# The softmax matrix of an attention kernel is turned by VectorE and two trips over DRAM instead of TensorE's transposes

## The chip, the cores and the metric

The kernel runs on one core of a Trainium2 chip. The metric is the device time of one execution in microseconds (us): the median over the runs, and beside it the span of one execution that the hardware profiler recorded. Engines are named as in the profile: PE is TensorE, DVE VectorE, ACT ScalarE, POOL GpSimd and SP SyncE, which here only issues transfers.

## The reference

For each of 64 sequences of 128 tokens a cross-attention with 16 heads of 128 runs over a context of 128 rows, and then a mixture of experts (8 experts, two for each token). All values are float32.

```python
h = layernorm(x)                                  # x: 64 x 128 x 512
q = rmsnorm((h @ Wq).reshape(B, Sq, 16, 128), gq)
k = rmsnorm((ctx @ Wk).reshape(B, Skv, 16, 128), gk)
v = (ctx @ Wv).reshape(B, Skv, 16, 128)           # ctx: 64 x 128 x 256
attn = softmax(einsum('bqhd,bkhd->bhqk', q, k) / sqrt(128))
x = x + einsum('bhqk,bkhd->bqhd', attn, v).reshape(B, Sq, 2048) @ Wo
x = x + moe(layernorm(x), router_w, w1, w2)       # top 2 of 8, SiLU gate
```

## The kernel before, in words

The attention runs in two passes of 8 heads each, and after them the experts run. A pass goes over 128 units. A unit is one sequence and four heads (a "quad"), so that an even and an odd unit make up one sequence, which the texts call a pair. Each engine has its own program, `unit(u, it, n)`, written out by hand in a fixed order, and the engines meet at semaphores. A loop body holds four units, `n` from 0 to 3. Work on quad `u` is spread over several units: in unit `u` its K, V and Q are made; the scores S follow in unit `u + 2`; the softmax (P) in the same unit; and the product with V (O) and the output product (Y) in unit `u + 3`. All large products take a high and a low part of each operand, three matmuls of 512 columns for each pair of blocks (`three`, L660 to L662).

The order on PE within a unit is K, O, S, V, Q, Y, and at the end the four transposes of P (L753, `ps_pt`). ACT then copies the transposed P from PSUM (L862, `pT`), and O of the next unit reads it. In pass 1 every odd unit also holds four transposes of the input (L674, `ps_qt`). In pass 2 VectorE also does the second layernorm, the router's products (`logits_of`, L921), the choice of experts (`choose`) and the entries of the lists (`enter`).

Q and K are turned in another way. VectorE transposes 32x32 blocks (`turn`, L1001), SP sends the blocks to a scratch tensor in DRAM (`send`, L552), waits for the landing, and fetches them back with four transfers that put each block in its place (`fetch`, L560). ACT packs the fetched Q (L805, `qT`). SP's order in an even unit is: send Q of the unit before, fetch K of the unit before, five loads and stores of the sequence (`xT`, `x`, `c`, `res`, or in pass 2 `xn_rows`), fetch Q, send K. In an odd unit one store stands in the place of the five. The fetch of K waits for the landing of K's send at the end of SP's unit before. In unit 1 of a pass SP also loads the later weights, between the fetch of K and the fetch of Q.

VectorE's order within a unit is: turn of Q of the unit before, (pass 2: `choose`, or three `logits_of`), the norm's mean squares (L878, waits for ACT's squares of K), the maximum of the scores and the bias `sbias` (L1023, L1025), the low part of O (L1030), the rest of the norm, the reciprocal of the softmax sum, the turn of K (waits for ACT's scaled K, L843, which comes behind ACT's exponentials, L834), and at the end of an even unit the addition of the residual to Y (L1078, `x_rows`), which waits for PE's Y of that same unit. POOL scales P (L1112).

Of the kernel before, what the change touches and what calls it, by code (L numbers as in the profile page):

```python
# [93 lines left out]
def build(nc, x, ctxT, Wq, Wk, Wv, Wo, gq, gk, router_w, w1T, w2T, out):  # L94
# [26 lines left out]
    q_moved, k_moved = (nc.dram_tensor(f"{n}_moved", (2, P, 512), F32).ap() for n in "qk")  # L121
# [4 lines left out]
    with ExitStack() as keep:  # L126
# [46 lines left out]
        with ExitStack() as att:  # L173
# [54 lines left out]
            p_sb, pT = sb("p_sb", [P, 512]), sb("pT", [P, 512])  # L228
# [154 lines left out]
            def attention_pass(ctx, pass_, route):  # L383
# [16 lines left out]
                DRAIN = 7 if route else 4  # L400
# [37 lines left out]
                def sems(names):  # L438
                    return [sem(n) for n in names.split()]

                ps_q, ps_k, ps_v, ps_qt, ps_s, ps_pt, ps_o, ps_y = (
                    ctx.enter_context(nc.psum_tensor(f"{n}_{pass_}", [P, 512], F32))
                    for n in ("ps_q", "ps_k", "ps_v", "ps_qt", "ps_s", "ps_pt", "ps_o", "ps_y"))
# [4 lines left out]
                if first_pass:  # L448
# [4 lines left out]
                k_mm, v_mm, q_mm, s_mm, pt_mm, o_mm, wo_mm = sems("k_mm v_mm q_mm s_mm pt_mm o_mm wo_mm")  # L453

                k_sq, q_sq, v_out, rs_ln, rs_guess, exp_done, pt_out, o_hi = sems(
                    "k_sq q_sq v_out rs_ln rs_guess exp_done pt_out o_hi")

                k_turned, q_turned, q_packed = sems("k_turned q_turned q_packed")
                q_sent, k_sent = sems("q_sent k_sent")
                q_here, k_here = (sems(f"{n}0 {n}1") for n in ("q_here", "k_here"))  # L460
# [15 lines left out]
                c_hi, c_split, p_scaled = sems("c_hi c_split p_scaled")  # L476
# [24 lines left out]
                def roots(u):  # L501

                    return there(u) or there(u, 4 if route else 1)

                def to_last(u):
                    return min(u, NU) if isinstance(u, int) else u

# [3 lines left out]
                def _(sp):  # L511
# [14 lines left out]
                    def load_c(q):  # L526
                        wait(sp, c_split, q.b - 1)
# [20 lines left out]

                    def send(m, blocks, turned, moved, sent):

                        wait(sp, turned, m.u + 1)
                        sp.dma_start(moved[m.s], blocks[:, m.s, :, :, :].rearrange("p j a b -> p (j a b)")  # L552
                                     ).then_inc(sent, 16)
# [39 lines left out]
                    def unit(u, it, n):  # L593
                        here = n // 2
                        if there(u, 1):
                            send(Quad(it, n - 1), q_blocks, q_turned, q_moved, q_sent)
                            fetch(Quad(it, n - 1), k_moved, k_sent, kT, k_here)
                        if isinstance(u, int) and u == 1:
# [9 lines left out]
                        if n % 2 == 0:  # L608
# [9 lines left out]
                            if seq(it, here - 1).there:  # L618
                                load_res(seq(it, here - 1))
                            if route and seq(it, here - 3).there:  # L620
                                store_n(seq(it, here - 3))
                        elif seq(it, here - 2).there:
                            store(seq(it, here - 2))
                        if there(u, 1):
                            fetch(Quad(it, n - 1), q_moved, q_sent, q_parts, q_here)
                        if there(u):
                            send(Quad(it, n), k_blocks, k_turned, k_moved, k_sent)
# [26 lines left out]
                def _(pe):  # L654
# [31 lines left out]
                    def unit(u, it, n):  # L686
# [3 lines left out]
                        if there(u):  # L690

                            wait(pe, c_split, here.b + 1)
# [4 lines left out]
                        if there(u, 3):  # L697

                            wait(pe, pt_out, u - 2)
                            wait(pe, v_out, u - 2)  # L700
                            wait(pe, o_lo, u - 3)
                            four(lambda c: pe.matmul(ps_o[:, c], v_sb[:, (n - 3) % VB, c], pT[:, c],  # L702
                                                     start=True, stop=True)).then_inc(o_mm, 1)
# [19 lines left out]
                        if route and j == 1 and there(u, 7):  # L723

                            routed = seq(it, n // 2 - 3)
# [15 lines left out]
                        if there(u, 3):  # L741

                            if isinstance(u, int) and u == 3:
                                pe.wait_ge(w_lo, len(pieces))
                            wait(pe, o_lo, u - 2)
                            if j == 1:
                                wait(pe, y_added, seq(it, n // 2 - 1).b)
                            out_product(1 - j, range(4)).then_inc(wo_mm, 1)
                        if there(u, 2):

                            wait(pe, p_scaled, u - 1)
                            wait(pe, pt_out, u - 2)
                            four(lambda c: pe.transpose(ps_pt[:, c], p_sb[:, c], ident[:, :])).then_inc(pt_mm, 1)  # L753
# [8 lines left out]
                def _(act):  # L762
# [35 lines left out]
                    def unit(u, it, n):  # L798
                        j, ahead = n % 2, seq(it, n // 2 + 1)
                        if there(u, 2):  # L800
# [5 lines left out]
                                                 scale=gqk[:, 2:3]).then_inc(q_packed, 1)  # L806
                        if there(u):
# [3 lines left out]
                        if there(u, 3):  # L811
                            wait(act, o_mm, u - 2)
# [586 lines left out]
```

## Time and profile before

| what | value |
|---|---|
| median of three runs | 3814.88 us (3812.15 to 19154.24) |
| profiled execution, own time | 3813.6 us |
| its span | 3811.9 us |
| pass 1, steady stretch | 237 to 1371 us |
| pass 2, steady stretch | 1677 to 2811 us |
| experts | from about 2881 us to the end |
| DMA, mean over the span | 163 GB/s |

The span is read by stretches, because the engines' shares over the whole span mix two passes and the experts. The busy time of PE counts overlapping matmuls, so the distance from one matmul's start to that of the next is the better reading of what PE needs.

### The profile page before, as it was taken

Reading aid. Unit: us, or ns where it says so; the run is one execution under the profiler, and the core shown is the slowest. Engines: PE = TensorE matmul, PEld = TensorE weight load, DVE = VectorE, ACT = ScalarE, POOL = GpSimd, SP = SyncE. Lnnn points to the kernel's source line nnn. Section 1 sums busy time; section 2 is a strip of 40 time slices with the busy share of each in tenths; the row PEclk is TensorE's granted clock in tenths of the full one; section 3 lists DMA queues with packets and bytes.
Section 4 is the critical chain, followed back from the end, with each engine's and each line's share of the span. In section 5 each row is a group of like instructions: output and inputs, shape, how many; then the busy total and the mean of one; then the engine's idle time right before and its main releaser. Section 6 shows DMA issues by size and latency. Waiting matters only on the chain. (4 is left out here: it accounts for less than half of the span.)

```text
span 3811.9 us, 83734 instructions
## 1 busy us (share of the span) xinstructions
PE 3667.9 (96%) x20132; PEld 3175.4 (83%) x20133; DVE 2245.5 (59%) x7065; ACT 2254.6 (59%) x9436; POOL 1102.9 (29%) x1054
## 2 busy tenths in 40 slices
PE   7999999999999988999999999999987999999999
PEld 5888888888888866788888888888876999999998
DVE  5555555555555545788888888888884333333333
ACT  6777777777777766667777677677761222222222
POOL 2222222222222211323323333333223333333333
PEclk9999999999999999999999999999998999999999
DMA  6566565656566555555555555555554545555443
GB/s 211 187 193 195 184 192 189 198 185 195 182 200 191 188 179 186 176 169 170 181 171 175 178 173 172 176 176 176 176 186 127 131 87 119 122 119 114 83 73 54
DMA packets 600210, 623.15 MB, mean 163 GB/s; under 512 B 88399, under 2 KB 395599, under 8 KB 600016
## 3 DMA queue, kind: packets, MB, share of 16 engines
q1 hardware_dynamic: 546368, 554.95, 46.3%
q0 software_dynamic: 34336, 67.28, 9.6%
q10 hardware_dynamic: 19440, 0.15, 0.3%
q8 instruction: 29, 0.48, 0.1%
q14 instruction: 37, 0.30, 0.0%
HBM read 336.99 MB, written 288.76 MB: 164 GB/s over the span
## 5 line engine op out<-in xcount | busy, mean ns | idle before, releaser
L1112 POOL TENSOR_TENSOR p_sb<-p_sb,rden 128x512 f32<-128x512 f32 x256 | 267.0, 1043 | 2015.9 <-DVE rden L1051 2015.9
L834 ACT ACTIVATE p_sb<-ps_s,sbias,sscale 128x128 f32<-128x128 f32 x1024 | 455.6, 455 | 180.1 <-DVE sbias L1025 180.1
L862 ACT ACTIVATE pT<-ps_pt 128x512 f32<-128x512 f32 x256 | 153.1, 598 | 451.3 <-PE ps_pt L753 451.3
L660 PE MATMUL ps_q<-slots,xT_h 128*128 128x512 f32 x1024 | 411.6, 402 | 0.4 <-DVE xT_l L914 0.4
L660 PE MATMUL ps_y<-slots 128*128 128x512 f32 x1024 | 399.0, 390 | 9.5 <-DVE slots L1030 9.5
L661 PE MATMUL ps_q<-slots,xT_h 128*128 128x512 f32 x1024 | 400.0, 391 | 0.0
L662 PE MATMUL ps_q<-slots,xT_l 128*128 128x512 f32 x1024 | 399.9, 391 | 0.0
L662 PE MATMUL ps_y<-slots 128*128 128x512 f32 x1024 | 399.5, 390 | 0.0
L661 PE MATMUL ps_y<-slots 128*128 128x512 f32 x1024 | 398.4, 389 | 0.0
L1221 POOL DMA_INDIRECT out<-yw,meta x135 | 213.1, 1578 | 477.8 <-DVE yw L1282 431.3
L921 DVE SCALAR_TENSOR_TENSOR ln_room<-x_rows,w_raw 128x512 f32<-128x512 f32 x512 | 339.2, 690 | 2.4
L711 PE MATMUL ps_s<-kT,qT 128*128 128x128 f32 x2048 | 279.3, 280 | 58.1 <-ACT qT L805 57.9
L711 PEld LDWEIGHTS ps_s<-kT,qT 128*128 128x128 f32 x2048 | 251.6, 193 | 68.3 <-ACT qT L805 67.7
L843 ACT ACTIVATE k_sb<-ps_k,rs 128x128 f32<-128x128 f32 x1024 | 294.0, 385 | 5.4 <-DVE rs L887 5.4
L782 ACT ACTIVATE junk_act<-ps_k 128x128 f32<-128x128 f32 x1024 | 268.0, 276 | 41.3 <-PE ps_k L662 41.0
L1291 DVE TENSOR_TENSOR hid<-ps_u,sg 128x352 f32<-128x352 f32 x135 | 70.8, 525 | 373.3 <-issue 330.6
L702 PEld LDWEIGHTS ps_o<-pT,v_sb 128*128 128x128 f32 x2048 | 267.2, 191 | 26.7 <-ACT pT L862 6.2
L782 ACT ACTIVATE junk_act<-ps_q 128x128 f32<-128x128 f32 x1024 | 279.6, 325 | 4.5 <-PE ps_q L662 4.5
L702 PE MATMUL ps_o<-pT,v_sb 128*128 128x128 f32 x2048 | 270.3, 275 | 4.1 <-ACT pT L862 4.1
L1001 DVE STREAM_TRANSPOSE k_blocks<-k_sb 128x512 f32<-128x512 f32 x256 | 180.3, 704 | 137.7 <-ACT k_sb L843 137.7
L782 ACT ACTIVATION_READ_ACCUMULATOR junk_act<-ps_q 128x1 f32 x1024 | 252.9, 257 | 0.0
L660 PE MATMUL ps_k<-slots,cT_h 128*128 128x512 f32 x512 | 225.2, 440 | 19.9 <-POOL slots L1098 9.6
(170 smaller groups left out, 9716.9 us busy)
## 6 DMA issues: line engine op xcount, KB each, us to landing
k_moved<-k_blocks SPq DMA_DIRECT2D x256, 256.0 KB, 2.1
q_moved<-q_blocks SPq DMA_DIRECT2D x256, 256.0 KB, 2.1
kT<-k_moved SPq DMA_DIRECT2D x1024, 64.0 KB, 2.0
q_parts<-q_moved SPq DMA_DIRECT2D x1024, 64.0 KB, 2.6
slots<-w_parts SPq DMA_DIRECT2D x64, 352.0 KB
ln_room<-in_x SPq DMA_DIRECT2D x64, 256.0 KB, 2.9
c_in<-in_ctxT SPq DMA_DIRECT2D x128, 128.0 KB, 3.5
xT_parts<-xT_h SPq DMA_DIRECT2D x64, 256.0 KB, 2.5
```

The lines of the kernel that those rows point to most:

```text
L660: pe.matmul(out_, a_h, b_h, start=start and i == 0, stop=False)
L661: pe.matmul(out_, a_h, b_l, start=False, stop=False)
L662: mm = pe.matmul(out_, a_l, b_h, start=False, stop=stop and i == len(terms) - 1)
L702: four(lambda c: pe.matmul(ps_o[:, c], v_sb[:, (n - 3) % VB, c], pT[:, c], start=True, stop=True)).then_inc(o_mm, 1)
L711: mm = pe.matmul(ps_s[:, h * P:(h + 1) * P].rearrange("p (i r) -> p i r", i=4), qT[:, h, :, :].rearrange("p i r -> p (i r)"), kT[:, m.s, : ...
L782: ins = nc.scalar.activation(junk_act[:, at + h, :], ps[:, h * P:(h + 1) * P], ACT.Square, accum_out=ss[:, at + h:at + h + 1])
L834: ins = nc.scalar.activation(p_sb[:, c], ps_s[:, c], ACT.Exp, bias=sbias[:, h:h + 1], scale=sscale[:, n % 2, h:h + 1], accum_out=den[:, h: ...
L843: ins = nc.scalar.activation(k_sb[:, c], ps_k[:, c], ACT.Copy, scale=rs[:, h:h + 1])
L921: ins = nc.vector.scalar_tensor_tensor(out=junk_dve[:, e % 4, :], in0=xn2[:, q.s, :], scalar=1.0, in1=rw_b[:, e, :], op0=ALU.mult, op1=ALU ...
L1001: return nc.vector.transpose(blocks, rows.rearrange("p (h j c) -> p h j c", h=4, j=4))
L1112: nc.gpsimd.tensor_tensor(heads4(p_sb[:, :]), heads4(p_sb[:, :]), over_heads(rden[:, :]), ALU.mult).then_inc(p_scaled, 1)
L1221: pool.indirect_dma_start(out=out[:, :], out_offset=bass.IndirectOffsetOnAxis(ap=meta[:, n, 0:1], axis=0), in_=yw[:, n % ROWS_IN, :], in_o ...
```

## The change

P is no longer transposed on PE. VectorE turns the 32x32 blocks of the scaled P at the start of the unit after the softmax; ACT sends the blocks to DRAM and SP fetches them back into a double-buffered `pT`. O and Y of a quad therefore run four units behind instead of three, and everything that follows Y (the residual, the second layernorm, the routing, the stores) runs two units later. The send of Q moves from SP's queue to ACT's, where the sends of P and Q stand between the packing of Q and the squares of K. SP fetches K, Q and P directly one after another and only then issues the sequence's loads and stores. The addition of the residual moves on VectorE from the end of an even unit to the place behind the turn of Q in a later even unit. PE's transposes of P and ACT's copy of them are gone. The loops write out three iterations ahead of the loop instead of two, and a pass drains over two more units.

```diff
-    with eng.Fori(2, n - 1) as i:
+    body(2)
+    with eng.Fori(3, n - 1) as i:
...
-            p_sb, pT = sb("p_sb", [P, 512]), sb("pT", [P, 512])
+            p_sb, p_blocks, pT = sb("p_sb", [P, 512]), sb("p_blocks", [P, 4, 4, 32]), sb("pT", [P, 2, 4, 4, 32])
...
-                DRAIN = 7 if route else 4
+                DRAIN = 9 if route else 6
...
+                def send(eng, m, blocks, turned, moved, sent):
+
+                    wait(eng, turned, m.u + 1)
+                    eng.dma_start(moved[m.s], blocks.rearrange("p j a b -> p (j a b)")).then_inc(sent, 16)
...
                     def unit(u, it, n):
                         here = n // 2
                         if there(u, 1):
-                            send(Quad(it, n - 1), q_blocks, q_turned, q_moved, q_sent)
                             fetch(Quad(it, n - 1), k_moved, k_sent, kT, k_here)
+                            fetch(Quad(it, n - 1), q_moved, q_sent, q_parts, q_here)
+                        if there(u, 3):
+                            fetch(Quad(it, n - 3), p_moved, p_sent, pT, p_here)
...
-                        if there(u, 1):
-                            fetch(Quad(it, n - 1), q_moved, q_sent, q_parts, q_here)
...
-                        if there(u, 3):
+                        if there(u, 4):
+
+                            m = Quad(it, n - 4)
+                            wait(pe, p_here[m.s], (m.before + 1) * 64)
+                            wait(pe, v_out, u - 3)
+                            wait(pe, o_lo, u - 4)
...
-                        if there(u, 2):
-
-                            wait(pe, p_scaled, u - 1)
-                            wait(pe, pt_out, u - 2)
-                            four(lambda c: pe.transpose(ps_pt[:, c], p_sb[:, c], ident[:, :])).then_inc(pt_mm, 1)
+                            wait(pe, o_lo, u - 3)
+                            if j == 0:
+                                wait(pe, y_added, seq(it, n // 2 - 2).b)
+                            out_product(j, range(4)).then_inc(wo_mm, 1)
...
+                        if there(u, 3):
+                            send(act, Quad(it, n - 3), p_blocks, p_turned, p_moved, p_sent)
+                        if there(u, 1):
+                            m = Quad(it, n - 1)
+                            send(act, m, q_blocks[:, m.s, :, :, :], q_turned, q_moved, q_sent)
                         if there(u):
                             wait(act, k_mm, u + 1)
...
-                        if there(u, 2):
-                            wait(act, pt_mm, u - 1)
-                            wait(act, o_mm, u - 2)
-                            nc.scalar.activation(pT[:, :], ps_pt[:, :], ACT.Copy).then_inc(pt_out, 1)
...
+                        if there(u, 3):
+
+                            wait(dve, p_scaled, u - 2)
+                            wait(dve, p_sent, (u - 3) * 16)
+                            nc.vector.transpose(p_blocks.rearrange("p j h r -> p h j r"),
+                                                p_sb.rearrange("p (h j c) -> p h j c", h=4, j=4)).then_inc(p_turned, 1)
...
+                        if j == 0 and there(u, 6):
+
+                            q = seq(it, n // 2 - 3)
+                            dve.wait_ge(wo_mm, u - 4)
```

How the instructions move is seen at three places. The first is PE in the loop of pass 1, at the border of two units: the last matmuls of Y, and the first of the next unit's K. Before:

```order
L660 MATMUL ps_y<-slots 128x512
L661 MATMUL ps_y<-slots 128x512
L662 MATMUL ps_y<-slots 128x512
L753 MATMUL ps_pt<-ident,p_sb 128x128 x4
L58 REGISTER_ALU
L660 MATMUL ps_k<-slots,cT_h 128x512
L661 MATMUL ps_k<-slots,cT_h 128x512
```

and now:

```order
L661 MATMUL ps_y<-slots 128x512
L662 MATMUL ps_y<-slots 128x512
L663 MATMUL ps_y<-slots 128x512
L58 REGISTER_ALU
L661 MATMUL ps_k<-slots,cT_h 128x512
L662 MATMUL ps_k<-slots,cT_h 128x512
```

The four transposes of P have left PE, and K follows Y directly.

The second place is VectorE at the start of an even unit in the loop of pass 2 (`q_blocks` and `p_blocks` take the turned blocks, L921 are three of the router's products). Before:

```order
L58 ISA
L1001 STREAM_TRANSPOSE q_blocks<-ps_q 128x4x4x32
L919 ISA
L921 SCALAR_TENSOR_TENSOR ln_room,logits<-x_rows,w_raw 128x512 x3
L58 REGISTER_ALU
L878 TENSOR_SCALAR nwt<-ss 128x10
```

and now:

```order
L58 ISA
L1010 STREAM_TRANSPOSE p_blocks<-p_sb 128x4x4x32
L58 REGISTER_ALU
L1002 STREAM_TRANSPOSE q_blocks<-ps_q 128x4x4x32
L1021 REGISTER_ALU
L1022 ISA
L58 ISA
L1026 TENSOR_TENSOR x_rows<-ps_y,res_in 128x512
L920 ISA
L922 SCALAR_TENSOR_TENSOR ln_room,logits<-x_rows,w_raw 128x512 x3
L58 REGISTER_ALU
L879 TENSOR_SCALAR nwt<-ss 128x10
```

The turn of P is new and stands ahead of the turn of Q, in every unit; the addition of the residual (L1026, before L1078 at the unit's end) now stands ahead of the router's products.

The third place is SP's queue in an odd unit of pass 2 (`kT`, `q_parts` and `pT` are the fetches). Before:

```order
L552 DMA q_moved<-q_blocks 128x512
L58 REGISTER_ALU
L560 DMA kT<-k_moved 32x4x128 x4
L543 ISA
L543 DMA out<-x_rows 128x512
L560 DMA q_parts<-q_moved 32x4x128 x4
L58 REGISTER_ALU
L552 DMA k_moved<-k_blocks 128x512
```

and now:

```order
L58 REGISTER_ALU
L560 DMA kT<-k_moved 32x4x128 x4
L560 DMA q_parts<-q_moved 32x4x128 x4
L58 ISA
L560 DMA pT<-p_moved 32x4x128 x4
L549 ISA
L549 DMA out<-x_rows 128x512
L58 REGISTER_ALU
L512 DMA k_moved<-k_blocks 128x512
```

The send of Q has left SP's queue, four transfers for P have come into it, and nothing of another kind stands between the send of K at one unit's end and the fetch of K any more.

## Rows read from the trace of the kernel before

**Rows 1.** The page, parts 1, 2 and 5: busy time; tenths in 40 slices; groups.

```profile
PE 3667.9 (96%) x20132; PEld 3175.4 (83%) x20133; DVE 2245.5 (59%) x7065; ACT 2254.6 (59%) x9436; POOL 1102.9 (29%) x1054
...
DVE  5555555555555545788888888888884333333333
...
L862 ACT ACTIVATE pT<-ps_pt 128x512 f32<-128x512 f32 x256 | 153.1, 598 | 451.3 <-PE ps_pt L753 451.3
```

**Rows 2.** Windows: stretch, length, busy PE, PEld, DVE, ACT, POOL, PEclk, DMA share, GB/s.

```profile
237.00:1371.00 1134.00, 1133.80 (x6154) 968.90 (x6153) 576.83 (x1640) 839.14 (x3658) 257.49 (x265) 1.00 0.61 191
...
1677.00:2811.00 1134.00, 1106.71 (x5932) 931.04 (x5931) 935.69 (x3488) 802.81 (x3589) 348.84 (x363) 1.00 0.55 175
2811.00:2881.00 70.00, 38.74 (x216) 30.83 (x214) 56.80 (x250) 26.07 (x104) 18.50 (x16) 0.85 0.46 148
2881.00:3811.00 930.00, 913.94 (x5400) 847.41 (x5400) 348.99 (x675) 218.40 (x541) 354.52 (x270) 0.99 0.51 105
```

**Rows 3.** Timeline of PE in pass 1: start, duration, instruction; transposes of P and input.

```profile
706.89 0.60 PE L753 MATMUL ps_pt<-ident,p_sb 128*128 128x128 f32 x4
...
717.33 0.60 PE L753 MATMUL ps_pt<-ident,p_sb 128*128 128x128 f32 x4
...
722.33 0.60 PE L674 MATMUL ps_qt<-ident,ln_room 128*128 128x128 f32 x4
...
728.26 0.60 PE L753 MATMUL ps_pt<-ident,p_sb 128*128 128x128 f32 x4
```

**Rows 4.** Waits of VectorE, 1677 to 2810: who waited for whom, us, times, longest.

```profile
DVE k_blocks L1001 <- ACT k_sb L843: 60.8, 104, 0.9
DVE x_rows L1078 <- PE ps_y L662: 44.3, 52, 1.2
DVE nwt L878 <- ACT junk_act L782: 16.6, 26, 1.2
DVE q_blocks L1001 <- DVE token L975: 15.1, 26, 0.6
DVE smax L1023 <- PE ps_s L711: 9.0, 27, 0.5
DVE nwt L878 <- DVE rt L946: 6.5, 25, 0.3
```

**Rows 5.** Waits of the other engines in the same stretch.

```profile
ACT qT L805 <- DMA q_parts<-q_moved: 63.7, 44, 2.5
...
PE ps_s L711 <- ACT qT L805: 27.1, 32, 1.6
```

**Rows 6.** Timeline of VectorE in pass 2: the turn of K and its successor.

```profile
2033.37 0.71 DVE L1001 STREAM_TRANSPOSE k_blocks<-k_sb 128x512 f32<-128x512 f32 x1 [0.88 <-ACT k_sb L843]
2034.00 0.65 DVE L921 SCALAR_TENSOR_TENSOR ln_room<-x_rows,w_raw 128x512 f32<-128x512 f32 x1
```

**Rows 7.** Timeline of SP's queue, an even unit of pass 1: fetches, first load.

```profile
729.65 1.80 SPq L560 DMA_DIRECT2D kT<-k_moved  x4
731.66 0.36 SPq L539 DMA_DIRECT2D xT_parts<-xT_h  x1
...
734.36 1.85 SPq L560 DMA_DIRECT2D q_parts<-q_moved  x4
```

**Rows 8.** Issues and landing: 300 to 1370 (two, median); 716 to 717 (one); extremes.

```profile
k_moved<-k_blocks SPq DMA_DIRECT2D x101, 256.0 KB, 2.1
...
q_parts<-q_moved SPq DMA_DIRECT2D x400, 64.0 KB, 2.5
...
k_moved<-k_blocks SPq DMA_DIRECT2D x1, 256.0 KB, 3.3
...
DMA to landing us min/median/max: 2.0/2.1/4.3
```

**Rows 9.** ACT's only transfers so far, in the experts: ns min/median/max.

```profile
L1245 ACTq DMA_DIRECT2D meta<-lists x135: 344/345/421, 2878.4 to 3767.7; - x135
```

**Rows 10.** Timeline of PE while pass 1 fills: the first scores.

```profile
45.81 1.43 PE L711 MATMUL ps_s<-kT,qT 128*128 128x128 f32 x5 [9.38 <-ACT qT L805]
```

More of the change, by code:

```diff
@@ L617, in unit @@
                                 load_c(seq(it, here + 2))
[L618 to L623, printed above, removed]
-                        if there(u, 1):
-                            fetch(Quad(it, n - 1), q_moved, q_sent, q_parts, q_here)
+                            if seq(it, here - 2).there:
+                                load_res(seq(it, here - 2))
+                            if route and seq(it, here - 4).there:
+                                store_n(seq(it, here - 4))
+                        elif seq(it, here - 3).there:
+                            store(seq(it, here - 3))
                         if there(u):
-                            send(Quad(it, n), k_blocks, k_turned, k_moved, k_sent)
+                            m = Quad(it, n)
+                            send(sp, m, k_blocks[:, m.s, :, :, :], k_turned, k_moved, k_sent)
                         if n == 3 and there(u):
@@ L690, in unit @@
                         if there(u):
-                            wait(pe, c_split, here.b + 1)
+                            wait(pe, c_step, (here.b + 1) * 2)
                             weights(u, UP_TO_K)
@@ L696, in unit @@
                                                for c in range(NCC)], True, True).then_inc(k_mm, 1)
-                        if there(u, 3):
-                            wait(pe, pt_out, u - 2)
[L700 to L703, printed above, removed]
+                        if there(u, 4):
[3 more added lines that the diff above has]
+                            wait(pe, o_lo, u - 4)
+                            for h in range(4):
+                                c = slice(h * P, (h + 1) * P)
+                                mm = pe.matmul(ps_o[:, c].rearrange("p (i r) -> p i r", i=4), v_sb[:, (n - 4) % VB, c],
+                                               pT[:, m.s, :, h, :], start=True, stop=True)
+                            mm.then_inc(o_mm, 1)
                         if there(u, 2):
@@ L823, in unit @@
                                 wait(act, ln1_step, ahead.b * LN + VARIANCE)
-                            if route and j == 1 and there(u, 5):
-                                wait(act, ln2_step, seq(it, n // 2 - 2).b * LN + VARIANCE)
+                            if route and j == 1 and there(u, 7):
+                                wait(act, ln2_step, seq(it, n // 2 - 3).b * LN + VARIANCE)
                             rsqrt_guess(rs0[:, :], ln_ss[:, :], ss[:, :], rs_ln, rs_guess, u)
@@ L849, in unit @@
                             xt_out(ahead)
-                        if route and j == 1 and there(u, 7):
-                            wait(act, gap_done, seq(it, n // 2 - 3).b + 1)
+                        if route and j == 1 and there(u, 9):
+                            wait(act, gap_done, seq(it, n // 2 - 4).b + 1)
                             nc.scalar.activation(pair_w[:, 1:2], pair_w[:, 0:1], ACT.Exp, scale=-1.0
@@ L1107, in unit @@
                         if there(u, 2):
-                            if route and j == 0 and there(u, 8):
+                            if route and j == 0 and there(u, 10):
                                 pool.wait_ge(route_step, (routed.b + 1) * ROUTE)
```

115 lines of the change are left out of this document (52 added, 63 removed).

## The prediction, made before the changed kernel ran

> **What bounds the kernel now.** I read the stretches first [rows 2]. In pass 1 PE has work in 1133.80 of 1134 us and VectorE in 577: PE sets the pace. In pass 2 PE's modelled share is still 98%, but VectorE is busy for 936 of 1134 us, and its share falls back with the experts [rows 1, 2], which the change doesn't touch. Then the border between units in pass 1 [rows 3]: an even unit takes 717.33 - 706.89 = 10.44 us, an odd one 728.26 - 717.33 = 10.93, a pair 21.37. The two differ by one thing, the four transposes of the input that only the odd unit holds. So a group of four transposes costs PE 0.49 us of its time, less than its duration of 0.60, since it overlaps its neighbours. Last I read the waits of pass 2 [rows 4]. The stretch holds 104 turns of K, so 52 pairs of 1133/52 = 21.80 us. VectorE's six waits sum to 152.3 us, 2.93 a pair; 18.87 us a pair are work.
>
> **Pass 1.** Removed from PE: one group of transposes in each unit, 2 x 0.49 = 0.98 a pair. PE alone would need 21.37 - 0.98 = 20.39. ACT loses a copy of 0.60 us [rows 1] and gains two sends. The only ACT transfers in the trace take its queue for 0.345 us [rows 9], so the two are bounded by 0.69 and, at twice that, 1.4; ACT is busy for 839 of 1134 us and the waits that it gains end in VectorE's turns, which stand at its unit's start. A turn takes VectorE 2034.00 - 2033.37 = 0.63 us [rows 6], twice a pair; half of VectorE is idle in this pass, and that is the cover. If POOL's scaled P were late, the turn of Q behind it would be late as well, and PE's next Q with it, but Q comes in the middle of PE's unit.
>
> What is not covered is SP's queue, which every transfer of K, Q and P passes, in a closed loop: send K, wait for its landing, fetch K, Q and P, issue the loads, send the next K. One fetch takes 1.85 us, with the step to a load 731.66 - 729.65 = 2.01; the five loads take 734.36 - 731.66 = 2.70 [rows 7], so one store some 0.54. An even unit needs 1.85 + 1.85 + 2.01 + 2.70 = 8.41, an odd one 5.71 + 0.54 = 6.25, and with 0.1 us to wake each time a pair takes 14.86 us plus the two landings. A send lands after 2.1 us in the median, and after 3.3 where it stands behind loads, as the send of K will at the end of each even unit [rows 8]. That makes 14.86 + 2.1 + 3.3 = 20.3, as long as PE's own loop.
>
> The landings won't stay so short. P adds 256 KB out and 256 KB back to a unit which now moves 191 GB/s x 10.69 us = 2.04 MB; with it the DMA share, 0.61 [rows 2], becomes 0.61 x 1.26 x 1.03 = 0.79, an estimate by bytes. I take 2.3 and 3.5, thus 20.7 for a pair. Bounds: 20.39 (PE alone) and 21.5 (both landings at 3.3). The pass has 64 pairs, of which I count 62: 62 x (20.7 - 21.37) = **-41.5 us**, from -61 to +8.
>
> Sends of P and Q leave from ACT while SP issues without pause, and both find the same busy engines. The Trainium skill (DMA: Bandwidth & Descriptors, Issuing engines are not separate DMA queues) says that transfers started by several engines end on the same 16 DMA engines, interleaved, so that a second issuer saves issue time only. By that rule no landing gets shorter through ACT's queue, and all are as those behind loads; this is the second rival.
>
> **Pass 2.** PE's 0.98 a pair is hidden here, because VectorE takes its place. Of VectorE's waits, those for ACT's scaled K (60.8 / 52 = 1.17 a pair) stay: between the bias and the turn of K nothing is moved, and ACT's exponentials take as long. Those that VectorE's own earlier instruction ends (15.1 and 6.5 us, 0.42 a pair) stay as well. The wait for Y (0.85 a pair) goes, since the residual is now added behind the turn of Q, when PE's Y of the unit before has ended. The wait for the scores (0.17) goes with PE's stall ahead of the scores, 27.1 us, behind which stands ACT's wait for the fetched Q, 63.7 us [rows 5]: Q is now sent at once by ACT and fetched ahead of the loads. That leaves 18.87 + 1.17 + 0.42 = 20.46, to which two turns of P add 1.26: 21.72. One wait is replaced: the mean squares wait for ACT's squares of K (16.6 us, 0.32 a pair, [rows 4]), and ACT now puts two sends ahead of these squares. In the even unit the added residual and three router products cover that; in the odd unit `choose` covers most. I take 0.2 a pair, between nothing and 1.0 (today's 0.32 and both sends at 0.345). Thus 21.92 for 21.80: 62 x 0.12 = **+7 us**, from -5 to +57.
>
> First the rows: in pass 1 the turn replaces 0.49 us of a saturated PE by 0.63 us of an idle half of VectorE, in pass 2 by 0.63 us of the engine that sets the pace. The Trainium skill (VectorE: DVE Perf Modes, Rules for kernel authors) gives a full 128x128 transpose to TensorE where PSUM will do as its destination. In pass 2 the rows agree with it; if it held in pass 1 too, the 41.5 us would be lost and the sum would be 3827, which I count with the second rival.
>
> **Ends of the passes.** When a pass drains, nothing covers P's way: turn 0.63, landing 2.1, four fetches 1.85, their landing 2.5 [rows 6 to 8], together 7.1, for 0.60 of transposes and 0.60 of copy [rows 1, 3]: +5.9, for two passes **+12 us**. The tail's PE clock is 0.85 already [rows 2]. When a pass fills, PE stands 9.38 us at the first scores [rows 10], because the first Q's fetch is queued behind the load of the late weights. The fetch now stands ahead of them, but the second K's send still stands behind them, so most of the stall should turn up one unit later; I take -3 a pass, **-6 us**, between 0 and -19.
>
> **Sum.** The profiled execution took 3813.6 us (its span 3811.9, the median of the runs 3814.88, so the three can be taken as one). 3813.6 - 41.5 + 7 + 12 - 6 = **3785 us**, 0.8% less. Its own range is 3755 to 3810. Differences under 2%, some 76 us, are what a measurement of this kernel can hardly tell from no change.
>
> **Rivals.**
>
> 1. *VectorE doesn't set pass 2's pace (0.12).* If the turns of P fell into the 1.17 us in which VectorE waits for ACT, a pair would take 18.87 + 0.42 + 1.26 = 20.55, next to PE's 21.80 - 0.52 - 0.98 = 20.3: 62 x (20.55 - 21.92) = -85 from the forecast, **3700 us**. For it: PE has the time, and ACT waits too. Against it: the turn stands at the unit's start, the wait in its middle.
> 2. *Every landing is slow (0.18).* With 3.3 us for each send of K a pair takes 14.86 + 6.6 = 21.5 in pass 1 and pass 2 stays at 21.92: 3813.6 + 8 + 7 + 12 - 6 = **3835 us**. For it: the share of 0.79, and that SP now issues three fetches without a gap. Against it: at 0.61 the median is still 2.1, the shortest 2.0 [rows 8]. The Trainium skill's rule on issuing engines, named above, points the same way.
> 3. *Slower: SP's queue sets the pace of both passes (0.08).* The loop 14.86 + L1 + L2 passes today's pair in pass 1 when the landings sum to over 6.5 us, and in pass 2 to over 6.9. At 3.8 each, between the 3.3 behind loads and the longest, 4.3 [rows 8], it is 22.5: 62 x (1.1 + 0.7) = +112, with the ends +6, **3930 us**. The place is SP's wait for the landing of K.
> 4. *ACT's sends hold up the squares of K (0.09).* At the bound of 1.0 a pair pass 2 takes 22.7: +56, and the sum 3813.6 - 41.5 + 56 + 6 = **3834 us**.
>
> That the change doesn't do what it says is no rival: PE's program holds no transposes of P any more.
>
> **How the numbers follow.** The forecast has 0.53, the rivals 0.12, 0.18, 0.08 and 0.09. The range reaches from 3720, between the forecast's good end and rival 1, to 3840, which takes in rivals 2 and 4; outside lie most of rival 1 and rival 3, together just under 0.2. Faster by over 2% (under 3739) are rival 1 and the forecast's tail: 0.15. Slower by over 2% is rival 3: 0.08. Within 2%: 0.77.
>
> **What would show it.** Pass 1: a pair of 20.4 to 20.9 us, and SP's waits for the landing of K among its largest. A PE without gaps there would show that PE still sets the pace; gaps ahead of the scores or of O, that SP does. Pass 2: a pair of 21.7 to 22.1 us, VectorE over 90% busy, its wait for scaled K unchanged at about 1.2 a pair, the one for Y gone, PE waiting for VectorE ahead of Y or of the routing's matmul, and almost no wait of ACT for fetched Q. Landings: 2.1 to 3.5 us. I am wrong if pass 2's pair falls below 21.2, if landings rise over 4 us, or if a send on ACT takes much more than 0.35 us.

## The result and the profile after

The changed kernel takes 4161.36 us (median of 4 runs, 4155.74 to 4169.09) where the kernel before takes 3813.52 in the same session: a ratio of 1.0916, 95% interval [1.0893, 1.0939], from which one run of the kernel before that took 19154.24 us is left out. It is 9% slower; the forecast was 3785 us and its range ended at 3840. The profiled span is 4158.4 us against 3811.9, so 346.5 us have to be found.

First the units. A unit's time is read from PE's first matmul for K: of unit 20 and of unit 126 in pass 1, of unit 150 and of unit 254 in pass 2. The timeline of PE after (start, duration, instruction), those four:

```profile
254.32 0.39 PE L661 MATMUL ps_k<-slots,cT_h 128*128 128x512 f32 x1
...
1503.84 0.39 PE L661 MATMUL ps_k<-slots,cT_h 128*128 128x512 f32 x1
...
1841.48 0.39 PE L661 MATMUL ps_k<-slots,cT_h 128*128 128x512 f32 x1
...
3122.63 0.39 PE L661 MATMUL ps_k<-slots,cT_h 128*128 128x512 f32 x1
```

1249.52 us for 106 units is 11.79 a unit, 23.58 a pair (before: 10.69 and 21.39); 1281.15 for 104 is 12.32 and 24.64 (before: 10.90 and 21.80). Between the same marks of the kernel before lie 1133.52 and 1133.68 us. So pass 1 lost 116.0 us and pass 2 147.5 in these stretches, the time up to unit 20 17.2, the border of the passes with its slow units 31.4, and the tail 34.5: together 346.5.

PE did get what it was promised. Where nothing holds it, a unit of after takes PE 9.96 or 10.44 us in pass 1 (10.44 and 10.93 in [rows 3]): the transposes' 0.49 is gone. But PE now stands ahead of O. The timeline of PE after, the last matmul of K and the next instruction (in brackets: idle before, and who ended it), and O's row on the page (count | busy, mean ns | idle before, and what ended most of it):

```profile
704.30 0.39 PE L663 MATMUL ps_k<-slots 128*128 128x512 f32 x1
707.62 1.55 PE L706 MATMUL ps_o<-pT,v_sb 128*128 128x128 f32 x8 [2.93 <-DMA pT<-p_moved]
```

```profile
L706 PE MATMUL ps_o<-pT,v_sb 128*128 128x128 f32 x2048 | 331.0, 312 | 352.1 <-DMA pT<-p_moved 351.6
```

The windows after, columns as in [rows 2], one from each pass; PE was full in the first of them before:

```profile
300.00:1300.00 1000.00, 909.87 (x4583) 762.94 (x4582) 512.29 (x1401) 631.81 (x2838) 207.46 (x213) 0.97 0.68 218
1700.00:2700.00 1000.00, 879.19 (x4296) 732.01 (x4295) 768.98 (x2791) 587.41 (x2712) 272.64 (x284) 0.94 0.65 197
```

No engine is full. VectorE has work in 769 of 1000 us in pass 2, where I had seen it over 90% busy. What is full is a queue. The waits of SP's queue over the span, first of after, then of before:

```profile
SPq L560 <- DMA k_moved<-k_blocks: 804.9, 206, 10.3
...
SPq L512 <- DVE k_blocks L1002: 6.3, 5, 2.6
```

```profile
SPq L552 <- DVE q_blocks L1001: 613.6, 225, 7.7
SPq L552 <- DVE k_blocks L1001: 344.5, 163, 4.1
...
SPq L560 <- DMA k_moved<-k_blocks: 39.3, 43, 5.4
```

Before, SP stood idle until VectorE had turned something: the queue was ahead of the work. After, K is practically always turned when SP comes to it, and SP's one large wait in the passes is for the landing of the send that it issued itself just before. That is a queue that sets the pace. The timeline of SP in pass 2 after, one pair:

```profile
2097.75 1.75 SPq L560 DMA_DIRECT2D kT<-k_moved  x4
2099.54 1.85 SPq L560 DMA_DIRECT2D q_parts<-q_moved  x4
2101.44 1.86 SPq L560 DMA_DIRECT2D pT<-p_moved  x4
2103.60 0.36 SPq L530 DMA_DIRECT2D xT_h<-xT_parts  x1
...
2106.28 0.78 SPq L512 DMA_DIRECT2D k_moved<-k_blocks  x1
2112.29 1.74 SPq L560 DMA_DIRECT2D kT<-k_moved  x4
...
2118.43 0.39 SPq L512 DMA_DIRECT2D k_moved<-k_blocks  x1
2119.13 0.34 SPq L578 DMA_DIRECT2D w_parts<-ew_h  x1
2119.67 0.67 SPq L578 DMA_DIRECT2D w_parts<-ew_l  x1
2120.52 1.01 SPq L572 DMA_DIRECT2D ew_in<-in_w2T  x1
2122.15 1.75 SPq L560 DMA_DIRECT2D kT<-k_moved  x4
```

The three fetches and the five loads take 2106.28 - 2097.75 = 8.53 us, as worked out ahead (8.41). From K's send to its fetch it is then 6.01 us, and 3.72 in the next unit, where SP issues three transfers of the experts' weights meanwhile, as it does in one unit of four. Over units 150 to 254 these steps are 6.28 us in the mean in even units and 3.48 in odd ones, and from K's fetch to the next send a pair takes 14.88, for which 14.86 was forecast: 14.88 + 6.28 + 3.48 = 24.64, the measured pair. The landing rows (issue, count, KB, median us) say the same; before and after, 1700 to 2700:

```profile
k_moved<-k_blocks SPq DMA_DIRECT2D x91, 256.0 KB, 3.9
```

```profile
k_moved<-k_blocks SPq DMA_DIRECT2D x81, 256.0 KB, 5.1
p_moved<-p_blocks ACTq DMA_DIRECT2D x81, 256.0 KB, 4.5
q_moved<-q_blocks ACTq DMA_DIRECT2D x81, 256.0 KB, 5.2
```

K's sends from SP's queue and Q's from ACT's land equally late, after 5.1 and 5.2 us. The Trainium skill (DMA: Bandwidth & Descriptors, Issuing engines are not separate DMA queues) has all issuers end on the same 16 engines, and this agrees. What stands ahead of a send in its queue is another matter (e2, e3).

### The profile page after: what moved, and what is told of

Same layout as the page of the kernel before. It is cut to its first block and busy times, and to the rows that moved or that the text cites. A ratio compares the mean times of both kernels' runs of the same rounds, so it can differ in the third digit from the quotient of the medians.

```text
span 4158.4 us, 82661 instructions
## 1 busy us (share of the span) xinstructions
PE 3698.5 (89%) x19108; PEld 3169.5 (76%) x19109; DVE 2386.0 (57%) x7331; ACT 2137.7 (51%) x9184; POOL 1104.0 (27%) x1054
## 5 line engine op out<-in xcount | busy, mean ns | idle before, releaser
L706 PE MATMUL ps_o<-pT,v_sb 128*128 128x128 f32 x2048 | 331.0, 312 | 352.1 <-DMA pT<-p_moved 351.6
L706 PEld LDWEIGHTS ps_o<-pT,v_sb 128*128 128x128 f32 x2048 | 292.0, 216 | 429.8 <-DMA pT<-p_moved 287.0
L805 ACT ACTIVATE qT<-q_parts,gqk 128x512 f32<-128x512 f32 x256 | 187.8, 734 | 402.3 <-DMA q_parts<-q_moved 401.9
L1040 DVE TENSOR_REDUCE smax<-ps_s 128x4 f32<-128x512 f32 x256 | 177.0, 691 | 348.0 <-PE ps_s L716 345.6
L716 PE MATMUL ps_s<-kT,qT 128*128 128x128 f32 x2048 | 321.3, 309 | 16.6 <-ACT qT L805 16.6
L716 PEld LDWEIGHTS ps_s<-kT,qT 128*128 128x128 f32 x2048 | 300.2, 225 | 18.3 <-ACT qT L805 18.3
L819 ACT ACTIVATE slots<-ps_o 128x512 fp32r<-128x512 f32 x256 | 154.8, 605 | 222.7 <-PE ps_o L706 221.8
```

Source lines behind the costliest of these rows:

```text
L706: mm = pe.matmul(ps_o[:, c].rearrange("p (i r) -> p i r", i=4), v_sb[:, (n - 4) % VB, c], pT[:, m.s, :, h, :], start=True, stop=True)
L716: mm = pe.matmul(ps_s[:, h * P:(h + 1) * P].rearrange("p (i r) -> p i r", i=4), qT[:, h, :, :].rearrange("p i r -> p (i r)"), kT[:, m.s, : ...
```

## The experiments

Three theories stood at the start. A: SP's loop of issues and landings is the pace. B: the traffic of P's trip is. C: ACT's sends and its wait ahead of qT are. Those that came later are named with their runs. Ratios are to the kernel before on the same chip; e4, e6 and e9 were timed once, so they have no interval. "Unit" is read as above for passes 1 and 2.

**e1: Q's part of the change alone.** P stays on PE.

```diff
-   send(Quad(it, n - 1), q_blocks, q_turned, q_moved, q_sent)      # SP, at the head
    fetch(Quad(it, n - 1), k_moved, k_sent, kT, k_here)
+   fetch(Quad(it, n - 1), q_moved, q_sent, q_parts, q_here)        # was behind the loads
...
+   act.dma_start(q_moved[m.s], ...).then_inc(q_sent, 16)           # ACT, behind qT
```

> The kernel before with one part of the change alone: Q's send on ACT behind qT and Q's fetch ahead of the loads; P stays on TensorE. Theory A (SP's own loop, that is K's send, its landing, the issues of the fetches and the loads, sets the pace of both passes of the kernel after): without P's four issues the loop is 14.86 - 3.7 = 11.2 us a pair and two landings, 18.8 us even with 3.8 each, less than before's 21.39, so the bound is no longer SP and the time is before's or a little under it, 3770 to 3815 us. Theory B (the DMA engines' traffic is the bound): the bytes are before's, so again about 3814. Theory C (Q's send on ACT, in order behind qT's wait for Q's own fetch, is what makes the change slow): most of the 348 us lost shows here too, 4000 or more.

Measured 3762.37 us, ratio 0.9864 [0.9847, 0.988]; units 10.68 and 10.55. 8 us under the interval that A gave, and C falls: moving Q's send was no loss. A and B both expected about the time of before, so this run doesn't part them. The window of pass 2 shows more:

```profile
1700.00:2700.00 1000.00, 999.66 (x5407) 845.71 (x5406) 855.42 (x3178) 732.12 (x3272) 318.49 (x332) 1.00 0.57 180
```

PE is busy for 999.66 of 1000 us. So pass 2 of the kernel before was not bound by VectorE: its 21.80 a pair fell to 21.09 with VectorE's work unchanged.

**e2, e3: K's send on ACT; the loads ahead of the fetches.** Two edits that keep every byte of after.

```diff
-   send(sp, m, k_blocks[:, m.s, :, :, :], k_turned, k_moved, k_sent)
+   send(act, m, k_blocks[:, m.s, :, :, :], k_turned, k_moved, k_sent)   # e2: behind qT, one unit on
...
-   fetch K, Q, P;  loads and stores;  send K
+   loads and stores;  fetch K, Q, P;  send K                            # e3
```

> The kernel after with K's send issued by ACT (behind qT, ahead of P's and Q's sends) instead of by SP: same bytes, same fetches, one issue moved. Theory A: SP no longer waits for a landing of its own send just issued, its loop falls to 14.86 us a pair of issues and loads, and TensorE, VectorE or ACT's round (qT 0.7, sends 0.3, landing 3.8, two fetches' issues 3.6, landing 2.0 = 10.4 a unit) are the bound at 20.7 to 21.9 a pair: 3770 to 3830 us. Theory B: same traffic, so 4160 within 20. Theory C: one more send behind qT, 4160 or more.

> The kernel after with SP's loads and stores of a unit written ahead of the three fetches instead of behind them, so that they are issued while K's send lands. Theory A: 0.54 us of one landing and 2.7 us of the other are covered by issues, and the sends of K are no longer behind the loads' traffic: pair 23.6 - 3.2 = 20.4 in pass 1 and 21.4 in pass 2 if nothing else holds, then TensorE and VectorE bound it at 20.7 and 21.9, about 3790 us, 3850 at most. Theory B: the same bytes in a unit, 4160 within 30. Theory C: ACT's round is not shortened, since Q's fetch still stands behind K's: over 4050.

e2: 3911.54 us, 1.0254 [1.0237, 1.0271], units 10.60 and 11.57. e3: 3973.98 us, 1.0424 [1.0407, 1.0442], units 11.14 and 11.50. With the traffic unchanged, 250 and 187 us came back: B in its plain form falls. Neither reached what A expected. In e2, K's send from ACT's queue, ahead of P's and Q's, lands sooner: after 4.4 us in the mean in even units and 2.5 in odd ones (1700 to 2700), where after has 6.3 and 3.4. SP still waits 273 of 1000 us in pass 2, now for K's and Q's landings alike, and what holds that pass at 11.57 was not tested further. In e3, K's landing did fall, here in 1700 to 2700, against 5.1 in after:

```profile
k_moved<-k_blocks SPq DMA_DIRECT2D x88, 256.0 KB, 2.6
```

These medians mix even and odd units; the means are 4.2 and 2.1 us for 6.3 and 3.4. So about a third of the landings went when K's send no longer stood directly behind its own queue's loads. But with that order the queue runs late in pass 1 in one unit of four, where three transfers of the experts' weights and five loads follow each other ahead of K's fetch (K sent at 730.87, fetched at 737.93, timeline of SP); PE's unit is then 12.7 to 16.4 us, and most others take 9.96 to 10.6.

**e4, e6: P's trip taken out; its issues alone put back.** In both, P's weights are left out of the result. They ran on two chips, where the kernel before took 3816.2 and 3819.1 us.

```diff
-   fetch(Quad(it, n - 3), p_moved, p_sent, pT, p_here)
-   send(act, Quad(it, n - 3), p_blocks, p_turned, p_moved, p_sent)
...
+   for part in range(4):                                                # e6 alone
+       sp.dma_start(small[part * 32:part * 32 + 32, m.s:m.s + 1], gq...[0:32, :])
```

> The kernel after without P's send and P's fetch: P is still turned by VectorE, TensorE waits for that, and reads a constant pT, so the attention's weights are left out of the result. 512 KB of traffic a unit and four issues on SP are gone. Theory A: loop 11.2 + two landings, at most 18.8 a pair, so TensorE and VectorE bound it: 20.4 to 21.9 a pair, 3740 to 3800 us. Theory B: traffic back to before's, the same 3740 to 3800. Theory C (Q's send on ACT and the wait of qT): still over 4050.

> The kernel e4 (no P trip, P's weights left out of the result) with four DMAs of 32 numbers each issued by SP where P's fetch stood: SP has the issues of the kernel after again, the traffic stays that of before. Theory A: loop 14.86 a pair plus the landings that e4 showed, two of 3.4, 21.7 at least, and with the 3.7 and 5.4 of after up to 23.6: 3850 to 4160 us. Theory B: traffic as in e4, so 3744 within 20.

e4: 3743.63 us, units 10.20 and 10.80. e6: 3971.78 us, units 10.99 and 11.76. Four issues of next to no bytes in each unit cost 228 us. SP's waits in e6, 300 to 1300, are those of after again, one wait and nothing else of weight:

```profile
SPq L562 <- DMA k_moved<-k_blocks: 214.3, 69, 3.8
SPq L551 <- DVE x_rows L1031: 0.2, 1, 0.2
```

The DMA share there is 0.58, below the 0.61 of before, and the kernel is still slow. B falls for this part: SP's issues alone make 228 of the 418 us between e4 and after, without P's bytes. In e4 pass 1 goes at PE's own 20.39 a pair, the forecast's lower bound; in pass 2 PE waits for VectorE, 1700 to 2700:

```profile
PE ps_y L660 <- DVE slots L1043: 20.9, 36, 0.8
PE ps_qt L732 <- DVE mask_b L940: 16.8, 45, 1.2
```

That is 21.59 a pair, where the forecast had 21.92 for a pass 2 bound by VectorE with P's turns on it. The Trainium skill (VectorE: DVE Perf Modes, Rules for kernel authors) gives a full 128x128 transpose to TensorE where PSUM will do as its destination. In pass 2 the runs agree (10.55 with PE's transposes in e1, 10.80 with VectorE's turns and no trip in e4); in pass 1, where VectorE is half idle, they go the other way (10.68 and 10.20, and 10.30 with the trip in e14 below).

**e5: P's fetch on ACT.** All bytes of after, four issues a unit moved from SP to ACT, behind V's copy.

```diff
-   fetch(Quad(it, n - 3), p_moved, p_sent, pT, p_here)                  # SP
+   wait(act, p_sent, (m.u + 1) * 16)                                    # ACT
+   act.dma_start(pT[...], by_quadrant[part]).then_inc(p_here[m.s], 16)  # x4
```

> The kernel after with P's fetch (wait for P's landing and four issues) taken from SP and put on ACT behind V's copy: the same bytes in a unit, four issues fewer on SP, four more on ACT. Theory A (SP's issues and the landings of its own K sends are the pace): loop 14.86 - 3.7 = 11.2 us a pair and landings of 3.7 and 5.4, 20.3, so TensorE bounds pass 1 at 20.4 a pair and VectorE pass 2 at the 21.6 that e4 showed: 3745 to 3800 us. Theory B (what counts is the traffic of P's trip, which e4 took out together with the issues): the traffic is back, so 4160 within 30. Theory C (ACT's round): four issues more on ACT, 4200 or more.

Measured 3861.02 us, 1.0112 [1.0095, 1.0129]; units 10.57 and 11.21. 300 of the 418 us between after and e4 come back with the bytes in place, and 117 stay: A's interval was missed by 61 us. Whether these 117 are P's traffic, as B has it, or ACT's four issues and its wait for P's landing, this run can't tell. Issues on SP alone cost 228 us (e6), the trip without them 117 (e5), and both together 418; the remaining 73 arise only where both meet, as one would expect of a loop of issues and landings.

**e9: Q's part undone, P's kept.**

```diff
+   send(sp, Quad(it, n - 1), q_blocks[...], q_turned, q_moved, q_sent)  # SP, at the head
    fetch(Quad(it, n - 1), k_moved, k_sent, kT, k_here)
-   fetch(Quad(it, n - 1), q_moved, q_sent, q_parts, q_here)             # now behind the loads
```

> The kernel after with Q's part undone: SP sends Q at the head of the unit and fetches it behind the loads, as in the kernel before; P goes over DRAM as in after. Theory A: SP's issues are 14.86 + 0.9 = 15.7 us a pair, and two landings of K of 3.7 to 5.4 less Q's issue that covers 0.45 of each, 23 to 25 a pair in all: 4100 to 4300 us. Theory C (Q's send on ACT behind qT is what costs): with it undone the time is back near 3785 to 3850.

Measured 4212.69 us, units 11.75 and 12.97 (23.49 and 25.93 a pair). The time lies in A's interval, but not for A's reason alone: in pass 1 K's landings sum to only 5.1 us a pair (means of even and odd units, 300 to 1300), and PE stands ahead of the scores, for qT and so for Q's fetch behind the loads, 89.9 of 1000 us in pass 1 and 144.4 in pass 2. Q's part is a gain in either company, 54 us in e1 (3816.2 to 3762.4) and 51 here (4212.7 to 4161.4), and P's part alone loses about 400, which is against C.

**e7: P over DRAM in pass 1 only.** Pass 1 as in e5, pass 2 as in e1.

> Pass 1 as in e5 (P over DRAM, its fetch issued by ACT), pass 2 as in e1 (P turned by TensorE, Q's send on ACT and Q's fetch ahead of the loads). Theory A: pass 1 goes at 10.20 a unit instead of e1's 10.68, 0.48 x 122 = 59 us less than e1's 3762, and the longer lag costs 3 to 14 in the drain: 3705 to 3720 us, under both kernels. Theory B: pass 1 stays at the 11.79 of the kernel after, 1.1 x 122 = 135 us more than e1: about 3900.

Measured 3766.26 us, 0.9862 [0.9846, 0.9879]; units 10.60 and 10.55. Better than before, but no better than e1, and A's number was missed by 46 us: pass 1 stays 0.40 a unit above e4. Was that P's traffic, at a DMA share of 0.75? Six runs with the same bytes asked.

**e8, e10, e11, e12: four orders of sends and loads.** Each changes pass 1 of e7.

```diff
    e8:   ACT: send Q; qT; send P            (e7: qT; send P; send Q)
    e10:  ACT: qT; send Q; squares; copy O; send P
    e11:  SP: loads; fetch K, Q; send K      (e7: fetch K, Q; loads; send K)
    e12:  e10 and e11
```

> The kernel e7 with, in pass 1, Q's send on ACT ahead of qT instead of behind it (a semaphore for each of the two slots), so that Q's send no longer waits for the fetch of the Q before it; issues and bytes unchanged. What is in question is the rest of pass 1: 10.60 us a unit in e7, 10.20 in e4, 0.40 x 122 = 49 us. Theory C' (ACT's round qT, Q's send, landing, fetch, qT holds it): the round is open, pass 1 falls to 10.20 to 10.35 a unit and the time to 3715 to 3740 us. Theory B' (the traffic of P's trip delays every landing, 4.1 instead of 2.9 for K): nothing about the traffic changes, 3766 within 12.

> The kernel e7 with P's send in pass 1 moved on ACT from right behind qT to behind O's copy, some 2 us later, so that Q's and P's 256 KB are not issued in the same 0.4 us; bytes and issues unchanged. Theory D (the landings are long because sends and loads are issued at the same moment): Q lands in about 3 instead of 3.6 to 4 us, qT's wait for Q's fetch (134 us) halves, pass 1 at 10.35 to 10.45 a unit: 3735 to 3750 us. Theory B' (the mean traffic makes them long): 3766 within 12. Theory C' fell with e8.

> The kernel e7 with SP's five loads and stores of a unit in pass 1 ahead of K's and Q's fetches, so that K's send stands behind fetches and not behind the loads' 1.3 MB; bytes and issues unchanged. Theory D: K lands in about 2.2 instead of 4.1 us, as it did in e3, SP's wait for it (258 us in 1000) mostly goes, pass 1 at 10.20 to 10.40: 3715 to 3745 us. Theory B': 3766 within 12, with longer landings elsewhere.

> The edits of e10 and e11 together in pass 1. Theory D: pass 1 at TensorE's own 10.20 a unit, 49 us less than e7: 3715 to 3735 us. Theory B': 3766 within 12.

e8: 3840.3 us, 1.0067 [1.0051, 1.0084], unit 11.28. e10: 3809.08, 0.9979 [0.9969, 0.9988], 11.00. e11: 3833.57, 1.0044 [1.003, 1.0058], 11.16. e12: 3833.73, 1.0043 [1.0029, 1.0058], 11.16. All four are slower than e7, against every theory. In e8, ACT's waits from 300 to 1300 say why:

```profile
ACT qT L810 <- DVE q_blocks L1014: 243.5, 88, 3.9
```

The send that was moved ahead waits for VectorE's turn of Q, and qT, which was ready, stands behind it. In e10 and e11 K's landing is 2.4 and 2.1 us where e7 has 2.6 (e7's row for 300 to 1300; 4.1, which I named, was its median over both passes), so theory D, that the simultaneous issue makes the landings long, had less to explain than I thought; PE's waits for pT ahead of O rose instead, from 15.7 us in 1000 (e7) to 51.0 and 53.9.

**e13, e14: VectorE's order, and P's send on SP.** What e7's trace showed in one odd unit, in VectorE's and ACT's timelines:

```profile
704.82 0.71 DVE L1015 STREAM_TRANSPOSE p_blocks<-p_sb 128x512 f32<-128x512 f32 x1 [0.66 <-DVE ss L902]
705.45 0.68 DVE L1007 STREAM_TRANSPOSE q_blocks<-ps_q 128x512 f32<-128x512 f32 x1
```

```profile
706.72 0.28 ACT L780 ACTIVATE junk_act<-ps_k 128x128 f32<-128x128 f32 x1 [3.03 <-DVE q_blocks L1007]
```

P's turn is first, waits for the scaled P, and holds up Q's turn; ACT's two sends wait for both turns, and the squares of K stand 3.03 us behind the sends.

```diff
    e13:  VectorE: turn Q; turn P            (e7: turn P; turn Q)
          ACT: qT; send Q; send P
    e14:  VectorE as e13;  ACT: qT; send Q
+         SP: send P; fetch K; fetch Q; loads; send K
```

> The kernel e7 with, in pass 1, VectorE's turn of Q ahead of its turn of P (which waits for GpSimd's scaled P) and on ACT Q's send ahead of P's. Theory E (the rest of pass 1's loss comes from the order on VectorE: in one odd unit of two P's scaling is late, P's turn waits, Q's turn stands behind it, and ACT stands 3.0 to 3.3 us at the two sends, 72.7 us in 1000): the stall shrinks to P's send alone, pass 1 gains 0.1 to 0.3 of its 10.60 us a unit: 3730 to 3755 us. Theory B' (the traffic of P's trip): 3766 within 12.

> As e13, with P's send taken from ACT and put on SP ahead of K's fetch, where SP waits for K's landing anyway. Theory E: ACT no longer stands at P's send, pass 1 at 10.25 to 10.45 a unit: 3725 to 3750 us. Theory A: SP has one issue more, and where P is turned late SP waits for it with K's and Q's fetches behind it: 3780 to 3850 us. Theory B': 3766 within 12.

e13: 3780.86 us, 0.9911 [0.9887, 0.9935], unit 10.77: worse than e7 and against theory E, since ACT now stands at P's send (117.7 us in 1000, for 72.7 at both sends in e7). e14: **3737.11 us** (3725.81 to 3740.91), 0.9792 [0.9775, 0.981], unit 10.30, 0.10 above PE's own. Theory E for e14 held, and with it B' fell for pass 1. A's own expectation for e14, that SP's wait for P's turn would cost 14 us or more against e7, was missed too: the wait is there, 84.7 us in 1000, and pass 1 is faster all the same. The window and the landings of e14, 300 to 1300:

```profile
300.00:1300.00 1000.00, 995.32 (x5241) 847.06 (x5240) 585.02 (x1598) 728.48 (x3253) 236.89 (x242) 1.00 0.79 249
```

```profile
k_moved<-k_blocks SPq DMA_DIRECT2D x97, 256.0 KB, 3.9
q_moved<-q_blocks ACTq DMA_DIRECT2D x97, 256.0 KB, 4.1
p_moved<-p_blocks SPq DMA_DIRECT2D x97, 256.0 KB, 4.2
```

No run has more traffic (share 0.79, 249 GB/s), the landings are longer than those of after in pass 1 (3.7 for K, 0.68), and PE is busy for 995 of 1000 us. So here long landings cost PE next to nothing; in after they cost, where SP waits in order for one and has its next fetches behind that wait.

**e15: e14's arrangement in both passes.** The whole change, with the queues' work dealt out otherwise.

> The kernel after in both passes (all of P's trip, all of its bytes) with e14's three moves: P's fetch on ACT behind V's copy, P's send on SP ahead of K's fetch, VectorE's turn of Q ahead of P's. Theory A and E (queues and order, not traffic): pass 1 as in e14, 10.30 a unit; pass 2 bound by VectorE at e4's 10.80 to the forecast's 10.96, or by SP's landings behind the five loads, up to 11.2 as in e5: 3765 to 3810 us, about what was forecast for the change. Theory B (traffic): 4160, or at the least e5's 3861.

Measured 3882.44 us, 1.0171 [1.0153, 1.0189]; units 10.32 and 11.63. A and E were missed by 72 us; pass 1 came as expected, pass 2 did not. There SP's own wait is, 1700 to 2700:

```profile
SPq L512 <- DVE p_blocks L1021: 227.3, 84, 3.8
SPq L560 <- DMA k_moved<-k_blocks: 151.6, 43, 5.0
```

In pass 1 the first of these waits is 85.4. I read this as VectorE turning P later in pass 2, where it also has the router's work; K's and Q's fetches stand behind P's send. In pass 2 no arrangement that was tried carries P over DRAM faster than e1's 10.55; whether one exists stays open, and so does what P's bytes themselves cost there (10.80 without the trip in e4, 11.21 and 11.63 with it in e5 and e15). e14, which leaves pass 2 to PE, is 2.1% faster than the kernel before, with the interval on both sides of 2%, and 10% faster than after.

## Why the prediction was wrong

- **The step that failed: the landings in SP's loop, "I take 2.3 and 3.5".** The loop itself was right, and so were its issues in pass 2: 14.88 us for 14.86. But from K's send to its fetch it took 6.28 and 3.48 us there, 9.76 for 5.8. In pass 1 these steps average 3.98 (95 sends between 236 and 1360), 7.97 a pair, and the issues 15.60: 23.57 of the measured 23.58. The issues' 0.74 more lie in the even units, which take 10.0 us from K's fetch to K's send behind the three transfers of the experts' weights and 8.7 elsewhere, where 8.41 was worked out. The "0.1 us to wake" has no row; where nothing is issued between, K's fetch starts 0.02 us behind the landing.
- **Why they were mis-sized.** I priced them in pass 1 of the kernel before [rows 8]. A row for the other pass was in reach, and I didn't read it: 3.9 in the median there (above), with one send behind five loads at 4.5 and the next at 2.0, the timeline's 2100.06 and 2110.90. 14.86 + 6.5 = 21.4 would have put SP's loop beside the 21.80 of pass 2 before any landing grew. And in that kernel Q's four fetches still stood between the loads and K's send; the timeline of SP before, the last load and what follows:

```profile
2097.51 0.36 SPq L547 DMA_DIRECT2D xn_rows<-x_rows  x1
2097.92 2.02 SPq L560 DMA_DIRECT2D q_parts<-q_moved  x4
2100.06 0.36 SPq L552 DMA_DIRECT2D k_moved<-k_blocks  x1
```

The change itself puts K's send directly behind the loads. The means of K's landings (300 to 1300 and 1700 to 2700; even units, behind five loads or stores / odd units, behind one) show what came with what:

| run | P's bytes to DRAM | SP's issues as in after | pass 1 | pass 2 |
|---|---|---|---|---|
| before | no | no | 2.9 / 2.0 | 4.8 / 2.0 |
| e1 | no | no, but Q's fetch ahead of the loads | 3.6 / 2.0 | 5.9 / 2.3 |
| e6 | no | yes | 4.0 / 2.8 | 6.0 / 2.7 |
| after | yes | yes | 4.3 / 3.2 | 6.3 / 3.4 |

So the landings of around 6 us in pass 2 are for the most part not P's traffic, from which I had estimated the growth: 5.9 of the 6.3 are there in e1. From e6 to after, where P's bytes come in, they grow there by 0.3 and 0.7 us; from e4 to e5 (5.9 / 2.2 to 7.0 / 2.6) by 1.1 and 0.4.

- **"Pass 2: VectorE takes its place" failed.** Its 152.3 us of waits [rows 4] were read as small change of a saturated engine, and the 18.87 us a pair left over as work, though it was busy for 935.69 of 1134 us [rows 2], 18.0 a pair. e1 shows that with the same work on VectorE a pair takes 21.09, bound by PE; what held pass 2 was Q's send and fetch, whose sign was PE's 27.1 us ahead of the scores [rows 5]. In the runs, PE waits for VectorE in pass 2 once P's turns are on it (e4, 21.59). That VectorE doesn't set the pace was rival 1's; its 3700 us needed SP's loop to be short.
- **Rival 3 named the mechanism and its place**, SP's wait for K's landing in both passes, with 0.08. Its price was too low, 3.8 for each landing and 3930 us, for 9.76 and 7.97 a pair; with the measured 23.58 and 24.64 its own formula gives 62 x (2.2 + 2.8) = 310 for 112. Rival 2, slow landings in pass 1 alone, had the larger chance because I held pass 2 for VectorE's.
- **Held:** PE's 0.49 a group of transposes (units of 9.96 and 10.44, e4's 20.39 a pair); the issue times in pass 2; the fill of pass 1, where K of unit 4 starts at 60.95 us instead of 65.23 (-4 for -3).
- **Missed on the small terms:** ACT's wait for fetched Q, which was to vanish, rose from 96.8 to 401.9 us, since Q's fetch is behind SP's wait for K. The fill of pass 2 gained 11 us (K of unit 128 to K of unit 132 in 43.25 instead of 54.22). The drain of pass 1 (unit 127's K to unit 128's) went from 42.17 to 56.75 us and that of pass 2 (unit 255's K to the experts' first transpose) from 64.96 to 94.11: +14.6 and +29.1 where +6 was counted for each. The four ends together cost 28 us for a forecast of 6; why the second drain is so long I didn't test.
- **Its own tests spoke.** "Gaps ahead of the scores or of O, that SP does" and "I am wrong if landings rise over 4 us" are what the trace shows (5.1 in the median of pass 2).

## What to carry to other kernels

The waits in a queue's timeline cover what is added to that queue, up to their length. Before adding issues, sum the queue's loop, with landings taken from the most crowded stretch of each stage and not from one in which the queue was waiting for an engine, and ask what the new order puts directly ahead of each send. Where an in-order queue or engine waits for a landing or a turn, look at what stands behind the wait; giving the waiting step to a queue that is idle at that moment (e14, pass 1: P's send where SP waits anyway, P's fetch on ACT) gained 29 us on e7, where shorter landings alone gained nothing (e10, e11). Where a stage has slack in the engine that would take the work and another has none, make the change in the first stage alone.

## What the runs showed of the hardware

The traffic was not what I feared. At a DMA share of 0.79 and 249 GB/s (e14, pass 1) PE was busy for 995 of 1000 us, though the 256 KB sends landed in about 4 us in the median instead of 2.1; at 0.58 (e6) the kernel was slow. Four transfers of 32 numbers each in a unit made SP's queue the bound and cost 228 us, 0.9 for each of 256 units, half of the 1.85 us that four fetches occupy it [rows 7]. In pass 2 a 256 KB send of K landed in 4.8 to 6.3 us in the mean behind five loads and stores of its own queue and in 2.0 to 3.4 behind one store (the table above). And a stall on a landing is paid for a second time on PE: its granted clock was 0.94 in pass 2 after (1.00 before). Behind the 2.93 us gap above it fell to 0.50, the lower level of 1.2 GHz (709.00 to 710.50), and O's eight matmuls took 1.55 us and the scores' eight 1.92; the next unit's, without a gap and at 1.00, took 1.05 and 1.06.
